# The first channel's convolution of groups 1 to 30 as three sums on pairs of chunks, and x sent ahead of the second channel's tiles

## What was changed

The first channel of groups 1 to 30 is convolved as the second channel is. It gets a buffer of even tiles of its own (`toe_e`, one, not two), its `toe` then holds differences of tiles, and `pairs`, `s_hi` and `s_lo` and their semaphores come in twos, one for each channel. `load_tiles` is cut in two, and the load of x of the group after next stands between the halves. Two scratch tiles of the start (`cx`, `qx`) now lie in `zs[2]`, which isn't needed then. The diff, without the declarations of buffers and semaphores and without VectorE's helpers, which get an index for the channel:

```diff
@@ -46,6 +46,8 @@
 ROW = P + NK * NI
 STEPS = 11
 
+FIRST = (0, 1, 2, 3)
+
 ROUND = 1.5 * 2.0 ** 23
 ROUND18 = 1.5 * 2.0 ** 5
 TWO_PI = 6.283184
...
@@ -248,6 +254,17 @@
 
             return 1 <= g < G - 1 if isinstance(g, int) else True
 
+        def first_too(g, k):
+
+            return paired(g) and k % UNROLL in FIRST
+
+        def count(j, it, k):
+
+            it, k = it + k // UNROLL, k % UNROLL
+            if j:
+                return UNROLL * it + k
+            return len(FIRST) * it + sum(1 for i in FIRST if i <= k) - (1 if 0 in FIRST else 0)
+
 
         @block.sync
         def _(sp):
...
@@ -271,18 +288,31 @@
                 sp.dma_start(filters[bass.ts(g, 4), P:ROW].rearrange("r (a i) -> a r i", a=NK),
                              k_parts[:, :, :, :].bitcast(F32).rearrange("a s t i -> a (s t) i")).then_inc(filter_written, 16)
 
-            def load_tiles(g, k):
+            def load_even_tiles(tile, g, channel, landed):
+                for part in range(2):
+                    sp.dma_start(tile[:, part, :, :].bitcast(F32), even_tiles[2 * g + channel][part])\
+                      .then_inc(landed, 16)
+
+            def load_first(g, it, k):
+
+                if first_too(g, k):
+                    if not (isinstance(g, int) and count(0, it, k) == 1):
+                        sp.wait_ge(middle_done[0], count(0, it, k) - 1)
+                    sp.wait_ge(filter_written, 16 * g + 16)
+                    load_even_tiles(toe_e, g, 0, e_loaded)
                 if not (isinstance(g, int) and g < 2):
 
                     sp.wait_ge(conv_half, 4 * g - 6)
-                sp.wait_ge(filter_written, 16 * g + 16)
-                sp.dma_start(toe[k % 2][:, :, :].bitcast(F32), toeplitz[2 * g]).then_inc(toe_loaded[k % 2], 16)
+                if not first_too(g, k):
+                    sp.wait_ge(filter_written, 16 * g + 16)
+                sp.dma_start(toe[k % 2][:, :, :].bitcast(F32), (difference if first_too(g, k) else toeplitz)[2 * g])\
+                  .then_inc(toe_loaded[k % 2], 16)
+
+            def load_second(g, k):
                 if paired(g):
                     if not (isinstance(g, int) and g < 3):
-                        sp.wait_ge(middle_done, g - 2)
-                    for part in range(2):
-                        sp.dma_start(toe_f[k % 2][:, part, :, :].bitcast(F32), even_tiles[2 * g + 1][part])\
-                          .then_inc(f_loaded[k % 2], 16)
+                        sp.wait_ge(middle_done[1], g - 2)
+                    load_even_tiles(toe_f[k % 2], g, 1, f_loaded[k % 2])
                 if not (isinstance(g, int) and g < 2):
                     sp.wait_ge(conv_half, 4 * g - 4)
                 sp.dma_start(toe_g[k % 2][:, :, :].bitcast(F32), (difference if paired(g) else toeplitz)[2 * g + 1])\
@@ -306,13 +336,17 @@
                     sp.dma_start(out[g - 3], zs[(k - 3) % 4][:, :, :, :].rearrange("p c j b -> p (c j b)"))\
                       .then_inc(out_stored[(k - 3) % 4], 16)
                 if there(g + 1):
-                    load_tiles(g + 1, k + 1)
+                    load_first(g + 1, it, k + 1)
                 if there(g + 2):
 
+                    if first_too(g, k):
+                        sp.wait_ge(s_ready[0], count(0, it, k))
                     sp.wait_ge(u_lo_ready, g + 1)
                     if paired(g):
-                        sp.wait_ge(s_ready, g)
+                        sp.wait_ge(s_ready[1], g)
                     sp.dma_start(us[k % 2][:, :, :, :], x_rev[g + 2]).then_inc(u_loaded[k % 2], 16)
+                if there(g + 1):
+                    load_second(g + 1, k + 1)
                 if there(g - 1):
                     sp.dma_start(xs[(k - 1) % 2][:, :, :, :], x[g - 1]).then_inc(x_loaded[(k - 1) % 2], 16)
 
@@ -366,13 +400,15 @@
                 nc.gpsimd.tensor_tensor(zs[k % 4][:, cs, :, :], zs[k % 4][:, cs, :, :], xs[k % 2][:, cs, :, :],
                                         ALU.add).then_inc(final, 1)
 
-            def add_pairs(g, it, k):
-
+            def add_pairs(g, it, k, j):
+
+                it, k = it + k // UNROLL, k % UNROLL
+                n = count(j, it, k)
                 pool.wait_ge(u_loaded[k % 2], 32 * it + 16 * (k // 2) + 16)
-                if not (isinstance(g, int) and g < 2):
-                    pool.wait_ge(s_lo_ready, g - 1)
-                nc.gpsimd.tensor_tensor(pairs[:, :, :], us[k % 2][:, 0::2, 1, :], us[k % 2][:, 1::2, 1, :],
-                                        ALU.add).then_inc(s_ready, 1)
+                if not (isinstance(g, int) and n == 1):
+                    pool.wait_ge(s_lo_ready[j], n - 1)
+                nc.gpsimd.tensor_tensor(pairs[j][:, :, :], us[k % 2][:, 0::2, j, :], us[k % 2][:, 1::2, j, :],
+                                        ALU.add).then_inc(s_ready[j], 1)
 
             def step(n, o, a, b, op):
 
@@ -416,10 +452,15 @@
             first_phases(4, HB, tab_pool)
 
             def group(g, it, k):
+                if first_too(g + 1, k + 1):
+                    add_pairs(g + 1, it, k + 1, 0)
                 if paired(g + 1):
-                    add_pairs(g + 1, it + (k + 1) // UNROLL, (k + 1) % UNROLL)
+                    add_pairs(g + 1, it, k + 1, 1)
                 if k == 0 and there(g + UNROLL):
                     place_rates(it + 1)
+                if first_too(g + 1, k + 1):
+
+                    pool.wait_ge(s_lo_ready[0], count(0, it, k + 1))
                 if there(g - 2):
                     residual(g - 2, it, k - 2, 0)
                     residual(g - 2, it, k - 2, 1)
...
@@ -452,19 +493,20 @@
                 nc.scalar.activation(u_hi[k % 2][:, :, :, :], us[k % 2][:, :, :, :], ACT.Copy)\
                   .then_inc(u_hi_ready, 1)
 
-            def split_pairs(g):
-
-                act.wait_ge(s_ready, g)
-                if not (isinstance(g, int) and g == 1):
-                    act.wait_ge(middle_done, g - 1)
-                nc.scalar.activation(s_hi[:, :, :], pairs[:, :, :], ACT.Copy).then_inc(s_hi_ready, 1)
-
-            def copy_middle(g):
-
-                act.wait_ge(middle_done, g)
-                act.wait_ge(z_half, 4 * g)
-                nc.scalar.activation(y[1][:, 0:HALF, :], y[1][:, HALF:NC, :], ACT.Copy, scale=-1.0)\
-                  .then_inc(copied, 1)
+            def split_pairs(g, it, k, j):
+
+                n = count(j, it, k)
+                act.wait_ge(s_ready[j], n)
+                if not (isinstance(g, int) and n == 1):
+                    act.wait_ge(middle_done[j], n - 1)
+                nc.scalar.activation(s_hi[j][:, :, :], pairs[j][:, :, :], ACT.Copy).then_inc(s_hi_ready[j], 1)
+
+            def copy_middle(g, it, k, j):
+
+                act.wait_ge(middle_done[j], count(j, it, k))
+                act.wait_ge(z_half, 4 * g - 2 + 2 * j)
+                nc.scalar.activation(y[j][:, 0:HALF, :], y[j][:, HALF:NC, :], ACT.Copy, scale=-1.0)\
+                  .then_inc(copied[j], 1)
 
             def scale_weights(g):
 
@@ -538,11 +580,15 @@
             def group(g, it, k):
                 if there(g + 1):
                     split(g + 1, it, k + 1)
+                if first_too(g, k):
+                    copy_middle(g, it, k, 0)
                 if there(g - 1):
 
                     act.wait_ge(logits_mm, g)
                     nc.scalar.activation(logit_t[:, :], logit_p, ACT.Identity, bias=rbias[:, 0:1])\
                       .then_inc(logit_t_ready, 1)
+                if first_too(g + 1, k + 1):
+                    split_pairs(g + 1, it, k + 1, 0)
                 if there(g - 1):
 
                     act.wait_ge(max_step, 3 * g)
@@ -551,11 +597,11 @@
                                                    bias=neg_max[:, j:j + 1], accum_out=esum[:, j:j + 1])
                     ins.then_inc(exp_done, 1)
                 if paired(g):
-                    copy_middle(g)
+                    copy_middle(g, it, k, 1)
                 if there(g - 1):
                     scale_weights(g - 1)
                 if paired(g + 1):
-                    split_pairs(g + 1)
+                    split_pairs(g + 1, it, k + 1, 1)
                 if k == 0 and there(g + UNROLL):
                     phases(it + 1)
                 if k == 1 and there(g + UNROLL - k):
...
@@ -959,8 +1007,9 @@
             def group(g, it, k):
                 tables_next = there(g + UNROLL - k)
                 if paired(g):
-                    split_pairs(g)
-                masked(g, it, k, 0, 0)
+                    split_pairs(g, it, k, 1)
+                if not first_too(g, k):
+                    masked(g, it, k, 0, 0)
                 if there(g + 1):
                     split(g + 1, k + 1)
                 if isinstance(g, int) and g == 0:
@@ -978,14 +1027,22 @@
                     weigh(g - 1)
                 if tables_next and k == 2:
                     make_tables(it + 1, 0, HB, *steady)
+                if first_too(g, k):
+                    masked_odds(g, it, k, 0)
```

(109 more changed lines are left out.)

## The computation

```python
Ct = Cc * (jnp.exp(dtA) - 1.0) / A
P = dtA[:, :, None] * jnp.arange(length, dtype=jnp.float32)
K = 2.0 * jnp.einsum('hn,hnl->hl', Ct, jnp.exp(P)).real
...
y = irfft(rfft(u, n=2*L) * rfft(K, n=2*L)[None], n=2*L)[..., :L] + u * D[:, None]
y = y * mask[:, None, :]
...
logits = flat @ router_weight.T + router_bias       # flat: (B*S, 1024), 64 experts
topk_w, topk_idx = jax.lax.top_k(softmax(logits), 8)
w_dense = zeros.at[rows, topk_idx].add(topk_w)
return x + flat * topk_w.sum(-1, keepdims=True) + w_dense @ expert_bias
```

## The kernel as it stood

| | us |
|---|---|
| time, median of 3 runs | 613.18 (610.62 to 617.85) |
| the profiled execution, its own time | 608.85 |
| its span in the profile | 606.6 |
| TensorE matmuls busy | 570.7 (94%) |
| VectorE busy | 476.1 (78%) |
| ScalarE (ACT) busy | 254.2 (42%) |
| GpSimd (POOL) busy | 207.5 (34%) |
| DMA engines, mean busy share by queue 1 | 86.8%, 186.14 MB, mean 307 GB/s |
| granted TensorE clock, mean | 0.992 |

### Its profile

One profiled execution on the slowest core, in us unless ns is written; L12 is line 12 of the kernel. 1 busy time (PEld: TensorE's weight loads), 2 busy tenths in 40 slices (PEclk: granted clock), 3 DMA queues, 4 the chain that ended last, 5 costly groups with the idle time before them and its releaser, 6 DMA issues.

```text
span 606.6 us, 11241 instructions
## 1 busy us (share of the span) xinstructions
PE 570.7 (94%) x3675; PEld 486.5 (80%) x3675; DVE 476.1 (78%) x940; ACT 254.2 (42%) x601; POOL 207.5 (34%) x127
## 2 busy tenths in 40 slices
PE   0498999999999999999999999999999999999995
PEld 0387888888888888878888798878888888888884
DVE  7875786888779887898778887798868887766875
ACT  4154632653354723644335542637226443322110
POOL 3300045433232434423344433223353333333433
PEclk9979999999999999999999999999999999999998
DMA  6278698999899999989999999989999999999843
GB/s 222 75 245 280 234 335 329 334 338 325 296 334 339 350 348 345 339 293 318 326 352 333 346 326 320 334 291 355 347 347 312 312 309 349 334 349 345 292 176 138
DMA packets 69512, 186.14 MB, mean 307 GB/s; under 512 B 8692, under 2 KB 40436, under 8 KB 57332
## 3 DMA queue, kind: packets, MB, share of 16 engines
q1 hardware_dynamic: 69492, 185.89, 86.8%
HBM read 151.14 MB, written 34.73 MB: 306 GB/s over the span
## 4 chain that ended last, share of the span: by engine, by line
PE 70%; DVE 15%; DMA 7%; issue 4%; ACT 2%; SPq 1%; DVEq 0%; ACTq 0%
PE y L1091 26%; PE y L1102 22%; PE bank_t L1136 7%; PE bias_p L1179 4%; PE bias_p L1181 4%; DMA us<-in_x_rev 4%; DVE u_lo L798 3%; DVE ph_int L635 2%; PE bank_s L1056 2%; DVE zs L881 1%; DMA filters<-k_parts 1%; PE bank_t L1155 1%; PE bank_s L1166 1%; DVE ph L639 1%; DMA toe<-filters 1%
## 5 line engine op out<-in xcount | busy, mean ns | idle before, releaser
L366 POOL TENSOR_TENSOR zs<-zs,xs 128x1024 f32<-128x1024 f32 x62 | 148.5, 2395 | 269.6 <-DVE zs L881 259.1
L1091 PE MATMUL y<-u_hi,toe 128*128 128x512 f32 (+3 forms) x768 | 209.4, 348 | 3.3 <-DMA toe<-filters 3.3
L1091 PEld LDWEIGHTS y<-u_hi,toe 128*128 128x128 f32 x768 | 136.5, 191 | 14.9 <-DMA toe<-filters 4.2
L1091 PE MATMUL y<-u_lo,toe 128*128 128x512 f32 (+3 forms) x384 | 133.3, 356 | 0.0
L1102 PE MATMUL y<-u_hi,toe_g 128*128 128x512 f32 x480 | 119.0, 321 | 0.0
L1102 PEld LDWEIGHTS y<-u_hi,toe_g 128*128 128x128 f32 x480 | 85.6, 189 | 5.2 <-issue 0.2
L452 ACT ACTIVATE u_hi<-us 128x2048 fp32r<-128x2048 f32 x32 | 61.2, 1914 | 62.9 <-DMA us<-in_x_rev 59.4
L798 DVE TENSOR_TENSOR u_lo<-us,u_hi 128x2048 fp32r<-128x2048 f32 x32 | 77.9, 2434 | 12.3 <-ACT u_hi L452 12.3
L881 DVE TENSOR_TENSOR zs<-zs,bias_p 128x1024 f32<-128x1024 f32 x62 | 75.3, 1214 | 5.1 <-PE bias_p L1181 5.1
L1091 PEld LDWEIGHTS y<-u_lo,toe 128*128 128x128 f32 x384 | 73.0, 190 | 7.9
L826 DVE TENSOR_TENSOR zs<-y,mask 128x512 f32<-128x512 f32 x68 | 46.8, 688 | 38.9 <-PE y L1091 38.7
(11 more groups left out here) (157 smaller groups left out, 787.7 us busy)
## 6 DMA issues: line engine op xcount, KB each, us to landing
us<-in_x_rev SPq DMA_DIRECT2D x32, 1024.0 KB, 11.4
toe_g<-filters SPq DMA_DIRECT2D x32, 1024.0 KB, 9.7
xs<-in_x SPq DMA_DIRECT2D x32, 1024.0 KB, 13.2
toe<-filters SPq DMA_DIRECT2D x31, 1024.0 KB, 6.0
out_dram<-zs SPq DMA_DIRECT2D x31, 1024.0 KB, 5.5
toe_f<-filters SPq DMA_DIRECT2D x60, 256.0 KB, 7.0
filters<-k_parts SPq DMA_DIRECT2D x32, 34.0 KB
out_dram<-zs SPq DMA_DIRECT2D x2, 512.0 KB, 2.7
```

Source lines behind the costliest of these rows:

```text
L366: nc.gpsimd.tensor_tensor(zs[k % 4][:, cs, :, :], zs[k % 4][:, cs, :, :], xs[k % 2][:, cs, :, :], ALU.add).then_inc(final, 1)
L1091: ins = nc.tensor.matmul(y[j][:, lo:hi, :], tiles[k % 2][:, part, d * P:(d + 1) * P], u[:, lo - d:hi - d, j, :], start=(n == 0), stop=(n = ...
```

## On the chip

Change in run time: +4.0%.

| | before | after |
|---|---|---|
| time, median of 4 runs, us | 613.52 | 637.18 (634.85 to 638.53) |
| the profiled execution's span, us | 606.6 | 634.8 |
| ratio to before, 95% interval | | 1.0397 [1.0353, 1.0441] |

The changed kernel is 4.0% slower. Some executions fall into a slower state of the chip, so every ratio here is of undisturbed runs only, and differences between kernels are taken from the ratios, times the 610 us that the kernel before took beside the experiments.

A forecast was written before the change was run, and what follows sets the result against it. TensorE bounds the kernel first, by a little; with the added tiles the transfers do, at 19.2 us a group against 18.5. So 30 x 0.7 = +21 us on 613 gives 634 us, range 600 to 658.

The forecast's parts named there:

- The length of a group: Mid-kernel, before the change: four groups take 74 us, so 18.5 us each.
- The price of the added transfers in DMA time: First channel's even tiles, two transfers of 256 KB a group: 1.5 us at mean rate, 2.4 us at about 220 GB/s.
- The upper end: Added even tiles at 2.4 us a group, since 512-byte pieces seem to move slower, by about 220 GB/s.
- The limit passes from TensorE to the transfers: Each group: TensorE would want 17.4 us, transfers 18.7 to 19.6 us, so transfers set the time; 19.2 taken.
- The TensorE saving is hidden: Matmul time saved, 1.06 us a group, doesn't show in the kernel's time because transfers become the limit.
- the 32 us of shorter matmuls: First channel's matmuls go from 6.67 to 5.61 us a group: 1.06 us less, 32 us over 30 groups.
- TensorE's clock: Mid-kernel TensorE was read as busy 73.3 of 74 us at full granted clock; no change of clock was priced.
- has room for one subtraction more: VectorE, busy 60 of 74 us mid-kernel, can take one more subtraction a group.
- the prediction's way to the other side: New tiles slip into DMA gaps, TensorE stays the limit: 590 us; faster by over 1% was given 0.18.
- doesn't change the bytes: Loading x earlier in the queue leaves the bytes moved the same; no time was assigned to it.
- The prediction's +21: Whole kernel: 30 groups times 0.7 us added, +21 us, with a group at 19.2 us.

## Review

### Why the prediction was right in time, and where its steps missed

It said 634 us (600 to 658), slower, because the added even tiles would make the transfers the limit and TensorE's saving wouldn't be seen. The kernel took 637.2. The main cause is the one named: the first channel's even tiles, 0.52 MB more a group. With their loads alone taken out, all computation kept, the changed kernel took 606.0 us, 0.993 of before instead of 1.040: they cost 28 us of it (differences are taken from the ratios here, times the 610 us of the kernel before). How they cost it was seen wrongly, and that the sum came within 3 us is in part luck.

Step by step:

- The length of a group. The prediction read "four groups take 74 us" from four issues in a window of 74 us, 18.5 us each. From the first to the last load of tiles a group is 17.42 us before and 18.44 after. The 24.02 MB of that window are then 4.2 groups, 5.7 MB each. A window should be cut at an event that repeats, not at round numbers.
- The price of the added transfers in DMA time, put at 1.5 to 2.4 us a group. The DMA share is 0.92 of 17.42 us before and 0.94 of 18.44 after, 16.0 and 17.3 us: about 1.3 us more, just under the low end. The upper end came from a guess that pieces of 512 bytes are dear, 0.9 us a group. They hardly are: with the same bytes in pieces of 2 KB the kernel still took 629.9 us, 3.2% over before, 5 us less in all, 0.2 us a group.
- "The limit passes from TensorE to the transfers", as the larger of two amounts. This step failed. With the measured 16.0 + 1.3 = 17.3 us, under the 17.42 of a group, its rule gives no loss at all. And the amount alone doesn't set the time: four kernels that moved the same 201.6 MB in the same 101,172 packets took 637.2 us (the changed kernel), 646.3 (x sent last but one, as before), 671.8 (the filter's write on ACT's queue) and 691.6 us (the old computation with the added loads, read by nobody). The last is 80 us over before, 2.7 us a group and not 1.5 to 2.4, with the DMA no busier, 0.91 against 0.92. What the chain that ended last shows in its place is a loop: the filter's write lands behind what is left in the queue, then the tiles can be issued, then x, then ACT's splits, and in the end the next filter. What is added to the queue adds to the time in that loop. The DMA's part of the chain is 29 to 42% in all kernels with the added loads and 0 to 7% in the kernel before and in those without these loads.
- "The TensorE saving is hidden." In this loop the new computation is not: with the same transfers in the same order the three sums took the kernel from 691.6 to 646.3 us, 43 us by the ratios. That is more than the 32 us of shorter matmuls, and what else is in it wasn't tried; the first matmuls of a group then need 0.5 MB of tiles and not 1 MB, which is a possible part. It is without the added transfers that the saving is nearly lost: 4 us are left, since TensorE worked 24.4 us less and was idle 22.2 us more.
- TensorE's clock had no term in the sum. Of the 30.4 us by which the span of the changed kernel exceeds that without the added loads, 16.5 are the same 3,675 matmuls taking longer (562.8 against 546.3 us) and 13.9 are idle time. The mean granted clock is 0.992 without these loads and 0.970 with them; 3.0% of 634.8 us less 0.8% of 604.4 is, as an estimate, 14 of the 16.5 us. So about half of what the transfers cost is seen as slower matmuls. That the clock fell because TensorE had been kept waiting is read from the order in the traces and not shown by a run of its own.
- VectorE "has room for one subtraction more". It had room by its busy share and not in its order: with the added loads taken out TensorE waited 26.5 us for VectorE's mixing and masking between 40 and 550 us, where it had waited 4.5 us in the kernel before, and removing the other channel's even tiles as well left the time at 606.1 us. So the prediction's way to the other side, 590 us if the tiles slip into gaps, was out of reach; 606 is the least that this computation gave.
- Sending x ahead "doesn't change the bytes", and so was given no price. It was worth 13 us (with it put back, 646.3 us, 1.061 of before).

The way from the old kernel to the new in three steps, in us: added transfers +80, three sums -43, x ahead -13, which is the +24 measured. The steps follow each other from kernel to kernel, so they add up by their making and prove nothing by it; in another order each could be worth something else (the transfers cost 28 us when taken out of the changed kernel, 80 when put into the old one). The prediction's +21 lies near because its price of the transfers was too low by far while it left out two gains: that is luck.

What stays open: how much of the loop is the wait for the filter's write. The kernel that sent the write by ACT's queue was meant to shorten it, but the write took 8 to 13 us there, and the kernel 671.8 us. With x put back behind the second channel's tiles the writes landed sooner, in 2.8 to 7.2 us instead of 6.9 to 10.0, but x later, and the kernel was slower by 13 us. A shorter write with all else kept wasn't tried.

### What to carry to other kernels

When a transfer is added to a queue, ask what stands in that queue behind the rest and starts the next round: here 34 KB that all tiles wait for. Price the added bytes in series with it as well as against the DMA's busy share, and look at the chain that ended last: its DMA part was 29% or more in every kernel of 630 us and over and 7% or less in those of 606 to 613. What the issuing engine waits for doesn't tell it: 280 us of waiting for filters before and 52 in the changed kernel look like time to spare that is gone, but with x put back it waited 196 us and the kernel was slower still. A saving on the busiest engine is worth what the second chain leaves; taking the competing cost out of the changed kernel gave that floor in one run, 606 us.

### What the runs showed of the hardware

A DMA busy share said little about a limit here: from 40 to 550 us it was 0.95 at 330 GB/s in the kernel without the added tiles and 0.84 at 304 GB/s with the second channel's out too, in the same time, 606 us.

A small write on a second queue didn't pass the full first one: 34 KB took 8.2 to 13.1 us in the chain there, and 6.9 to 10.0 us behind the other transfers on the same queue.

Waits of TensorE seem to cost twice. In the kernel with the write on ACT's queue (us, busy of PE, PEld, DVE, ACT, POOL, PEclk, DMA share, GB/s):

```profile
333.00:338.00 5.00, 5.00 (x38) 4.05 (x36) 2.00 (x4) 0.35 (x2) 1.51 (x1) 1.00 1.01 405
338.00:343.00 5.00, 2.03 (x16) 1.65 (x13) 1.42 (x1) 3.30 (x4) 3.34 (x3) 0.87 1.07 376
343.00:346.00 3.00, 3.00 (x12) 2.71 (x11) 2.86 (x10) 0.67 (x4) 1.36 (x1) 0.50 1.03 404
...
349.00:352.00 3.00, 3.00 (x24) 2.88 (x23) 2.14 (x3) 2.53 (x8) 2.42 (x1) 1.00 1.05 331
```

TensorE worked 2.03 of 5 us, and in the next three microseconds the granted clock is 0.50, the lower of its two levels, 1.2 GHz; 24 matmuls of the convolution took 6.29 us there; 24 such matmuls took 3.79 us in the kernel without the added tiles, at full clock. The Trainium skill, "TensorE: Matmul & The Clock Gate", "What's actually happening", gives 1.2 GHz for the idle state and 2.4 GHz for the busy one; the rows at 0.50 and 1.00 agree, and 0.87 is then a stretch with both in it. In the changed kernel the same is seen: TensorE worked 2.33 of the 5 us from 125 us on, at 0.87, and the next five were granted 0.79. The mean granted clock was 0.992 before and in the kernel without the added loads, and 0.970 in the changed one, where the same 3,675 matmuls took 562.8 us and not 546.3.
